# Row variance in the expert stage: batch statistics on VectorE, or a sum of squares on ScalarE

**Profile.** How to read it: one execution, slowest core, us unless ns; L and a number is a source line. 1 busy time by engine, 2 the same in 40 slices (tenths; PEclk the granted TensorE clock), 3 DMA queues, 4 the chain that set the end, 5 groups by cost and what they waited for, 6 DMA issues and landing times.

```text
span 581.2 us, 8337 instructions
## 1 busy us (share of the span) xinstructions
PE 528.7 (91%) x2745; PEld 360.2 (62%) x2745; DVE 373.9 (64%) x1041; ACT 247.9 (43%) x498; POOL 89.1 (15%) x93
## 2 busy tenths in 40 slices
PE   1779999999999999999999999966898999999897
PEld 0335444455479888799999999853454444444345
DVE  4787787777876456448885322696655656564768
ACT  2889778677645434046664212351222122222110
POOL 4011111100000000000000000024143434354410
PEclk9989999999999999999999999987999999999999
DMA  8500000000020006091018212997899999999777
GB/s 305 185 1 2 1 1 1 1 1 0 2 73 0 1 1 218 0 358 69 1 60 339 73 56 70 425 350 231 304 394 417 417 417 417 413 419 413 284 267 290
DMA packets 31257, 105.70 MB, mean 182 GB/s; under 512 B 4912, under 2 KB 10033, under 8 KB 23404
## 3 DMA queue, kind: packets, MB, share of 16 engines
q1 hardware_dynamic: 21212, 86.09, 38.1%
q0 software_dynamic: 4880, 9.78, 4.6%
q10 hardware_dynamic: 5120, 9.26, 4.5%
HBM read 93.49 MB, written 17.84 MB: 192 GB/s over the span
## 4 chain that ended last, share of the span: by engine, by line
PE 63%; DMA 18%; DVE 10%; issue 6%; ACT 2%; DVEq 0%; POOL 0%; SPq 0%; POOLq 0%
DMA BIG<-xx_rows,TIDX 12%; PE PS L516 8%; PE PS L515 8%; PE PS L517 8%; PE PS L590 6%; PE PS L545 6%; PE PS L553 5%; DMA XG<-xx_rows,TIDX 5%; PE PS L619 4%; PE PS L620 4%; PE PS L732 3%; PE PS L579 3%; PE PS L805 2%; PE PS L790 2%; DVE BIG L1231 2%
## 5 line engine op out<-in xcount | busy, mean ns | idle before, releaser
L515 PE MATMUL PS<-ROUND 128*128 128x416 f32 (+3 forms) x232 | 83.8, 361 | 0.0
L516 PE MATMUL PS<-ROUND 128*128 128x416 f32 (+3 forms) x232 | 83.5, 360 | 0.0
L517 PE MATMUL PS<-ROUND 128*128 128x416 f32 (+3 forms) x232 | 83.4, 359 | 0.0
L805 PE MATMUL PS<-BIG 128*64 128x512 f32 x232 | 55.4, 597 | 8.4 <-DVE BIG L1213 7.3
L1038 DVE BATCH_NORM_STATS2 BST<-BIG 128x6 f32<-128x416 f32 (+1 forms) x36 | 20.7, 590 | 43.8 <-ACT BIG L1399 35.2
L939 DVE TENSOR_TENSOR BIG<-PS,BIG 128x280 f32 (+17 forms) x69 | 30.7, 445 | 24.7 <-PE PS L579 20.2
L619 PE MATMUL PS<-ROUND 128*128 128x416 f32 (+3 forms) x120 | 43.6, 363 | 2.3 <-DVE ROUND L955 1.8
L515 PEld LDWEIGHTS PS<-ROUND 128*128 128x128 f32 (+1 forms) x232 | 43.5, 188 | 2.6
L517 PEld LDWEIGHTS PS<-ROUND 128*128 128x128 f32 (+1 forms) x232 | 43.5, 188 | 2.5
L516 PEld LDWEIGHTS PS<-ROUND 128*128 128x128 f32 (+1 forms) x232 | 43.5, 188 | 2.4
L545 PE MATMUL PS<-BIG 128*128 128x512 f32 (+1 forms) x80 | 43.5, 657 | 0.7 <-ACT BIG L1291 0.7
(11 more groups left out here) (252 smaller groups left out, 954.5 us busy)
## 6 DMA issues: line engine op xcount, KB each, us to landing
BIG<-in_we SPq DMA_DIRECT2D x54, 1024.0 KB
XA<-in_we SPq DMA_DIRECT2D x6, 1024.0 KB
y_rows<-KVB SPq DMA_DIRECT2D x19, 256.0 KB
BIG<-y_rows SPq DMA_DIRECT2D x9, 512.0 KB, 7.2
BIG<-in_we SPq DMA_DIRECT2D x8, 512.0 KB
BIG<-in_wqkvp ACTq DMA_DIRECT2D x3, 1024.0 KB, 14.8
XA<-in_x SPq DMA_DIRECT2D x9, 256.0 KB, 9.0
xx_rows<-XA ACTq DMA_DIRECT2D x9, 256.0 KB, 3.6
```

The source lines that it names most:

```text
L515: mm(o, ah, bh, start=first, stop=False)
L516: mm(o, ah, bl, start=False, stop=False)
L517: return mm(o, al, bh, start=False, stop=last)
L805: ins = mm(PS[64 * j:64 * j + 64, b, :], HT[:, s, 128 * f2 + 64 * j:128 * f2 + 64 * j + 64], buf[:, 1024 + 512 * f2:1024 + 512 * f2 + 512] ...
```

**Old kernel.**

| what | value |
|---|---|
| time, median of 3 runs | 585.58 us (581.22 to 1364.25) |
| the profiled execution: its span | 581.2 us |
| PE busy, whole span | 528.7 us (91%) |
| DVE busy | 373.9 us (64%) |
| ACT busy | 247.9 us (43%) |
| POOL busy | 89.1 us (15%) |
| chain that ended last: gathers from xx_rows | 12% into BIG and 5% into XG |
| DVE waiting at L1184 for gathers, 385 us to the end | 35.2 us and 16.2 us |
| one ACT_TABLE_LOAD | 1283 ns |
| DMA rate, 435 to 540 us | 413 to 418 GB/s, share 1.01 to 1.02 |
| DMA rate, 540 to 555 us | 220 GB/s, share 0.55 |

**Computes.**

```python
def _layernorm(x, axis=-1, eps=1e-05):
    m = jnp.mean(x, axis=axis, keepdims=True)
    v = jnp.var(x, axis=axis, keepdims=True)
    return (x - m) / jnp.sqrt(v + eps)
...
    buf = jnp.zeros((E, C, d), x.dtype).at[se, posc].add(xr)
    h = jax.nn.gelu(jnp.einsum('ecd,edf->ecf', buf, W1), approximate=False)
    y = jnp.einsum('ecf,efd->ecd', h, W2)
...
x = x + _L0_ffn_ref(_layernorm(x, axis=-1)[None], L0_ffn_hash_proj, L0_ffn_W1, L0_ffn_W2)[0]
```

**Change tried.** The sum of squares of each gathered pair is taken by ScalarE, `squares(r + 2)` right behind the gelu of pair r. VectorE no longer reads the gathered rows for statistics; it turns two sums into two inverse roots behind each odd `hid` copy, where it turned statistics into roots behind each even one.

```diff
-            def spread(p):
-                for j in range(2):
-                    r = 2 * p + j
-                    dve.wait_ge(sd_xg[r % NX], 16 * (r // NX + 1))
-                    V.bn_stats(BSX[:, j, :], XG[r % NX]).then_inc(s_xst, 1)
-                    dve.wait_ge(s_xst, r + 1)
-                    ins = V.bn_aggr(MVX[:, j, :], BSX[:, j, :])
-                link(ins)
-                link(V.tensor_scalar(VHX[:, 2 * p:2 * p + 2], MVX[:, :, 1], 1e-5, 0.5, ALU.add, ALU.mult))
-
             def root(p):
+                dve.wait_ge(s_xst, 2 * p + 2)
+                link(V.tensor_scalar(VHX[:, 2 * p:2 * p + 2], SQX[:, 2 * p:2 * p + 2], 0.5 / D, 0.5e-5, ALU.mult, ALU.add))
...
-            spread(0)
             root(0)
...
-                    if r == 0:
-                        spread(1)
-                    if r % 2 == 0 and r // 2 + 1 < 16:
+                    if r % 2 == 1 and r // 2 + 1 < 16:
                         root(r // 2 + 1)
-                    elif r % 2 == 1 and r // 2 + 2 < 16:
-                        spread(r // 2 + 2)
...
+            def squares(r):
+                act.wait_ge(sd_xg[r % NX], 16 * (r // NX + 1))
+                if r:
+                    act.wait_ge(s_xst, r)
+                A.activation(SQUARE, XG[r % NX], ACT.Square, accum_out=SQX[:, r:r + 1]).then_inc(s_xst, 1)
+
+            squares(0)
+            squares(1)
             for step in ro:
...
                     A.activation(HG[:, s, :], PS[:, b, 0:256], ACT.Gelu, scale=RSTD[:, r:r + 1]).then_inc(moved[b], 1)
+                    if r + 2 < 32:
+                        squares(r + 2)
```

More of the change, by code:

```diff
@@ L405, in gnn_mix_moe @@
         RAW, POSf, QS = scr(20), scr(20), scr(20)
-        NM2, RSTD, VHX = scr(NT), scr(32), scr(32)
+        NM2, RSTD, VHX, SQX = scr(NT), scr(32), scr(32), scr(32)
         BSX = scr(12).rearrange("p (j a) -> p j a", j=2)
@@ L422, in gnn_mix_moe @@
         HG = S1[:, 900:1412].rearrange("p (s d) -> p s d", s=2)
+        SQUARE = S1[:, 1412:1924]
         HT = TM2[:, 3, :].rearrange("p (s d) -> p s d", s=2)
```

**After the run.** The kernel needs nearly the same time, 0.27% less.

The kernel after takes 582.03 us (median of 20 runs, 580.63 to 583.82) against 583.49 us for the kernel before in the same comparison. The ratio is 0.9973 with a 95% interval of 0.9962 to 0.9984: faster by a quarter of a per cent, some 1.5 us, where 8 to 10 us had been forecast. The single disturbed run of before, 1364.25 us, is left out of the ratio.

The account below looks back on a forecast made before the run. It held that a ring of waits between gathers and VectorE bound the kernel from about 420 us, then TensorE. 13.5 us gained, less 2 to 3, 0.7 and perhaps 1 or 2, gave 8 to 10: 574 us, range 567 to 583.

Parts of the forecast that it names:

- The ring of gather, statistics, addition and next gather: From about 420 us, waits between gathers and VectorE set the old pace: 10 us a turn, two pairs each.
- 25 pairs times 0.54 us: Pairs 6 to 31: TensorE needs 4.40 us a pair instead of 4.94, so 13.5 us less.
- late roots behind the one-hot tables: Near the end, one-hot tables on VectorE push two inverse roots later, costing 2 to 3 us in all.
- 0.7 us at the start: At the kernel's start, the first squares on ScalarE were to cost 0.7 us.
- The weights fill the DMA until about 541 us: Weight transfers do not get shorter; the last product needs its weights about then, perhaps costing 1 or 2 us more.
- Square might force table loads between gelus: On ScalarE, two loads of 1283 ns a pair, each gelu about 1 us late: 595 us; slower had chance 0.06.

**Why the prediction missed.**

The main cause of the small gain is the weight stream. After the change TensorE ran a pair of experts every 4.40 us until it met the weights at pair 23, and from pair 24 on they came every 5.98 us. The up matmuls (the products with the first weights) of pairs 23 to 30 waited 11.3 us in all (9.4 + 1.9 us in the list of waits). At pair 22 the changed kernel was 7.03 us ahead of the kernel before, at pair 30 only 0.65 us. Shown by taking the cause away: with the late pairs multiplying by weights that were already in the ring, and the last two pairs' loads left out, the changed kernel took 572.06 us, 0.9818 of the kernel before; as it stands it is at 0.9973. The same loan, with the same loads left out, moved the kernel before only to 0.9967, so the lighter traffic is not what did it.

The forecast was a gain of 8 to 10 us and a time of 574 us, which puts the start near 583 us; the gain was 1.5 us. That 582.03 us still lies inside the stated range of 567 to 583 us, and within 2%, is not to the credit of the reasoning: it had no limit of this kind in it.

Point by point:

- **The ring of gather, statistics, addition and next gather binds the old middle; without it TensorE runs at 4.40 us a pair.** Right. The transposes that begin each pair follow one another by 4.40 us from 429 to 508 us, and up to 502 us the chain of waits there holds TensorE alone.
- **25 pairs times 0.54 us, less 2 to 3 us for late roots behind the one-hot tables and 0.7 us at the start, makes 8 to 10 us.** These terms were sized about rightly, though for the second and third no row gave the size. With weights lent on both sides the change is worth 10.0 us by the medians (582.09 - 572.06) and 8.7 us by the ratios. The late roots (two, which VectorE finishes behind tables of 1.45 us that it builds for the last pairs) cost 2.2 us there. For the start, the kernel after shows 0.55 us of idle TensorE before its first up matmul, behind ScalarE's first squares.
- **The weights fill the DMA until about 541 us, which "may eat 1 or 2 us more".** This term failed. It took the time at which the DMA stops being full for the time at which the last weights are there, and its size had no working behind it. By the landing records the weights of pair 30 came at 550.15 us already in the kernel before, 2.1 us ahead of their up matmul; so, with weights that land as they did, a faster middle could bring that pair forward by some 2 us at most. In the kernel after they came at 551.50 us and the up matmul started at 551.64; with weights lent it starts at 540.81. The term is 10.8 us at that pair, not 1 or 2.
- **Square might force table loads between gelus.** It did not: the kernel before has eight table loads, and the kernel after the same eight. The square takes 621 ns and its sum a further 191 ns. The Trainium skill, "ScalarE: Activation LUTs", section "Table sets: the hidden batching unit", says that cheap functions, relu and copy among them, are in every set as filler; in this trace Square beside gelu behaves the same way.

How 541 us came to be read: the old DMA share was 1.02 until 540 us and 0.55 from 540 to 555. It does not drop at once. These are three of the windows of the kernel after (stretch, us, then PE, PEld, DVE, ACT and POOL busy with counts, clock, DMA share, GB/s):

```profile
541.00:543.00 2.00, 2.00 (x16) 1.18 (x14) 1.05 (x7) 0.63 (x2) 0.00 (x0) 1.00 0.99 402
545.00:547.00 2.00, 0.64 (x6) 0.57 (x8) 1.18 (x2) 0.18 (x1) 1.45 (x1) 1.00 0.75 305
549.00:551.00 2.00, 1.83 (x12) 0.78 (x8) 0.93 (x2) 0.56 (x3) 0.00 (x0) 1.00 0.36 148
```

The last weights for pair 30, which landed at 551.50 us, are among those that trickle in here. Which of the 16 DMA engines ran late, and why, these rows don't tell.

What could have been read beforehand from the old trace is the rate of the weight queue. These are lines of its DMA view from 460 to 480 us (packets, MB, share of the engines; then loads and the size of one):

```profile
q1 hardware_dynamic: 956, 6.96, 84.0%
q0 software_dynamic: 658, 1.34, 17.4%
...
BIG<-in_we SPq DMA_DIRECT2D x8, 1024.0 KB
```

The weight queue (q1) moved 6.96 MB, and a pair needs two loads of 1024 KB, 2.10 MB, so the stream gives a pair every 20 x 2.10/6.96 = 6.0 us. At 4.40 us a pair it would have to move 477 GB/s, more than the 415 GB/s that all queues together reached at a full DMA. The Trainium skill, "DMA: Bandwidth & Descriptors", section "Specifications", gives 435 GB/s as the ceiling of the fabric; the trace, with 413 to 418 GB/s, stays under it. A ring, even of ten pairs, only puts off the moment at which such a pace runs dry. It was running dry in the kernel before too: its weights led their up matmul by 12.3 us at pair 22 and by 2.1 us at pair 30. And the faster pairs did not get their weights sooner but later, by 1.35 us at pair 30. The DMA was full in both kernels, and from 460 to 480 us of the kernel after the queue of the gathers and scatters (q0) moved 1.45 MB instead of 1.34, the weight queue 6.81 instead of 6.96; that the one took its share from the other is the likely reason and was not tested. The description of the kernel ahead of the prediction had the ring at fourteen pairs, which made the lead look longer still.

The prediction also took the change as one thing. With the statistics left on VectorE and only the places of statistics and roots moved, the kernel took 581.47 us, 0.9971 of the kernel before: the same gain, at the same 4.40 us a pair. In the old ring a statistics instruction of 0.70 us was part of each turn; once the wait had moved, TensorE set the pace, and the 25.7 us of work that left VectorE show nowhere in the time.

**What to carry to other kernels.**

Before a stage is credited with a faster pace, set the bytes that each step must bring in against the rate of the queue that brings them, step by step; a prefetch ring hides the deficit for as many steps as it holds a lead, and then nearly the whole gain comes back as waits. That the old trace shows no wait for a transfer says only that it came before the engine did; by how much is told by when it landed, and here that was 2.1 us at pair 30. And where an engine in program order stands in a loop, try moving its wait before moving its work to another engine.

**What was not expected of the hardware.**

With the places moved alone, TensorE's granted clock fell after two of its waits for weights, of 1.96 and 2.12 us, though in the kernel after waits of nearly the same length left it at full speed. The windows of the run with the places moved alone (the same columns):

```profile
517.00:520.00 3.00, 1.04 (x10) 0.79 (x11) 2.88 (x7) 0.59 (x1) 1.54 (x2) 1.00 1.02 415
520.00:523.00 3.00, 3.00 (x18) 1.91 (x16) 0.00 (x0) 0.42 (x1) 1.04 (x2) 0.59 1.01 419
```

and of the kernel after:

```profile
520.00:523.00 3.00, 1.15 (x13) 0.79 (x12) 0.47 (x2) 0.59 (x1) 1.72 (x3) 1.00 1.02 413
523.00:527.00 4.00, 3.54 (x24) 1.81 (x20) 1.23 (x3) 1.50 (x4) 1.33 (x2) 1.00 1.02 418
```

In the first, TensorE is busy for 1.04 of 3 us, and the next 3 us run at a mean clock of 0.59, part of them at 1.2 rather than 2.4 GHz; the up matmul behind the wait of 1.96 us took 2.88 us instead of 1.95, and the one behind the wait of 2.12 us took 3.62 us. In the second it is busy for 1.15 of 3 us, with a wait of 1.85 us, and the clock stays at 1.00; behind the longest wait of that kernel, 1.94 us, it stays there too. So a wait for a transfer can cost more than its own length. What tells the two cases apart was not tried.
